# TensorE's order in a selective-scan layer: contraction behind the pair, output products apart

## The chip, the cores and the metric

The kernel runs on one core of one Trainium2 chip. The metric is the device time of one execution in microseconds; every time below is in us unless marked ns. One execution was also taken by the hardware profiler, and all rows are from it.

## The reference

A residual layer on x of shape (4, 1024, 512). With d_inner 1024 and a state of 16 per channel it computes, cut to what matters:

```python
xr, gate = jnp.split(x @ W_in.T, 2, axis=-1)
xr = xr + t_emb[:, None, :]
xc = silu(conv4(xr) + b_conv)                       # causal, per channel
xn = layernorm(xc) * ln_g + ln_b
Bm, Cm, dt = jnp.split(xn @ W_xproj.T, 3, axis=-1)
dt = jnp.tanh(dt @ W_dt.T + b_dt) * 0.01
Ad = 1.0 + dt * (-jnp.tanh(A_log))
Bd = Bm * jnp.minimum(norm(xn), 1.0)
def step(h, ad, bd, xt, ct):
    h = jnp.clip(h * ad[:, :, None] + bd[:, :, None] * xt[:, None, :], -10.0, 10.0)
    return h, jnp.einsum('bd,bdh->bh', ct, h)
y = ys + D * xn
return x + (y * silu(gate)) @ W_out.T
```

## The kernel before

The sequence of 1024 tokens is cut into 32 chunks of 32 steps (T = 32). The scan is serial: each step is two VectorE instructions on 128 partitions (4 batches x 2 halves of the channels x 16 states) by 512 columns, a multiply-add that reads the step's input from a PSUM bank (L1119, writes w) and a clip in SBUF (L1124, writes g, eight buffers). Everything else of neighbouring chunks runs beside it, and each engine's order is written out by hand, without a scheduler. The function `one(k, kp)` of the TensorE program goes through steps t = 0 to 31 of chunk k and places work at each step by tests on t and by the tables at the head of the file:

- **pair** (`bring_pair`, L400): two products of bf16 parts, 64 rows each, that bring the inputs of two scan steps into two of four banks xb. The pair placed at an even step t serves steps t+2 and t+3 and waits until the multiply-adds before step t have read their banks.
- **contraction** (`contract`, L415): contracts the states of four steps with C into y_ps, in four column strips (tile_position). It waits for the clip of the last of the four. Before, it stands at steps 1, 5, 9, ...; the one at step 1 belongs to the chunk before.
- **y_turn** (L431): transposes the rows of y of 16 steps, at step 4 (second half of the chunk before) and step 27 (first half of this one).
- **output product** (`out_part`, L438): eight products of the chunk before into o_ps, at the steps of OUT_AT.
- **in-projection** (`in_quad`, L375): XR0_AT and XR1_AT place the four parts each of the two halves of the next chunks' xr (b_bank), GATE0_AT and GATE1_AT those of the gate (a_bank, b_bank).
- **to_channels** (L484): transposes of normalised tokens for the D term into a_bank, half 0 at step 11, half 1 at step 21. **select** (L474, SEL): brings decays and C into a_bank, at step 17.
- to_tokens (L463), raw_stats (L452), x_transpose (L391) and turn_u (L491) for the chunks that come.

An engine takes its instructions in order, so a wait holds all that stands behind it. ScalarE (order in its own `one`) empties the banks: tap products from b_bank (`taps_of`, L716, 16 instructions a half), D products from a_bank (`times_d`, L736), decays (`decays`, L825 to L828), y_row (L677), y_sum (L686). a_bank and b_bank are each one bank, so the next user waits until ScalarE has emptied it. GpSimd does the convolution's sums (L234 to L242), layer norm's scale and shift, y_sum plus the D term (L1149) and the product with the gate (L1157). SyncE issues all DMAs.

The program lists 4 instructions for an in_quad in float32; in the trace each float32 matmul is two. The steps named below are those of the code; the chunks with all parts of the work are k = 1 to 28.

Of the kernel before, what the change touches and what calls it, by code (L numbers as in the profile page):

```python
# [37 lines left out]
XK = XROWS * 4 * B  # L38


XR0_AT, XR1_AT, OUT_AT = (5, 6, 7, 8), (14, 15, 16, 18), (10, 11, 12, 15, 18, 19, 20, 22)
GATE0_AT, GATE1_AT = (23, 24, 26, 27), (28, 30, 31, 31)

V_BCONV, V_G, V_B, V_D, V_TEMB, V_ALL = TAPS, TAPS + 1, TAPS + 2, TAPS + 3, TAPS + 4, TAPS + 4 + B
# [38 lines left out]
def build(nc, x, vec, w_in, w_out, w_bc, w_dtx, w_dt, nvec, sel, ident, perm, mask, out):  # L83
    with ExitStack() as ctx:
# [127 lines left out]
        def at(k, which):  # L212

            return isinstance(k, int) and k == which

        def has(k, lo, hi):

            return lo <= k <= hi if isinstance(k, int) else True
# [141 lines left out]
        def _(pe):  # L360
            def open_a(k, place):
                n = job_a(k, place)
                if not isinstance(n, int) or n >= 1:
                    pe.wait_ge(a_free, n)
# [69 lines left out]
            def out_part(k, jh):  # L434

                if jh == 0:
                    pe.wait_ge(gated, k * 2 + 2)
                mm = pe.matmul(o_ps[:, :], yg[:, B * jh:B * jh + B, :], w_out_s[:, jh, :],  # L438
                               start=(jh == 0), stop=(jh == NT - 1))
                if jh == NT - 1:  # L440
                    mm.then_inc(o_full, 1)
# [37 lines left out]
            def to_channels(k, np_, h):  # L479

                open_a(k, (A_BK0, A_BK1)[h])
                pe.wait_ge(x_ready, k * 2 + (3 + h))
                for j in range(4):
                    mm = pe.transpose(a_bank[:, P * j:P * j + P], x_tok[np_][h][:, P * j:P * j + P], order_s[:, :])  # L484
                mm.then_inc(a_full, 1)
# [33 lines left out]
            def chunk_zero():  # L519

                x_transpose(-3, A_XT)
                channel_rows()
                pe.wait_ge(xt_ready, 1)
                pe.wait_ge(first_loaded, FIRST * DMA)
                project_in(b_bank, b_full, 0)
                pe.wait_ge(proj_loaded, PROJ * DMA)
                for jh in range(NT):
                    mm = pe.matmul(o_ps[:, 32 * jh:32 * jh + 32], w_dtx_s[:, jh, :], w_dt_s[:, :], start=True, stop=True)
                mm.then_inc(w_dt_made, 1)
                pe.wait_ge(second_loaded, SECOND * DMA)  # L530
                project_in(y_ps, early_full[1], 1)
                x_transpose(-2, A_XT)
                weight_sums()

            def chunk_one():

                to_tokens(-2, 0)
                to_tokens(-2, 1)
                raw_stats(-2)
                pe.wait_ge(xt_ready, 2)  # L540
                pe.wait_ge(rows_ready, 4)
                project_in(xb[0], early_full[0], 0)
                project_in(xb[1], early_full[1], 1)
                select(-1, 0)
                turn_u(-2)
# [31 lines left out]
            def one(k, kp):  # L577
                if at(k, -3):
                    chunk_zero()
                    return  # L580
                if at(k, -2):
                    chunk_one()
                    return
                if at(k, -1):
                    chunk_two()
                    return
                np_ = (kp + 1) % 2
                scan, back = has(k, 0, NCH - 1), has(k, 1, NCH)
                front1, front2a, front2b = has(k, 0, NCH - 4), has(k, 0, NCH - 3), has(k, 0, NCH - 2)
                for t in range(T):  # L590
                    if t % 2 == 0:
                        p = t // 2 + 1
                        if p < PAIRS and scan:
                            bring_pair(k, kp, p)
                        if p == PAIRS and front2b:
                            for part in range(SPLIT):
                                pe.wait_ge(xs_loaded[part], (k + 2) * (XS_DMAS[part] * DMA))
                            pe.wait_ge(uw_loaded, (k + 2) * (UW_DMAS * DMA))
                            bring_pair(k + 1, np_, 0)
                    if t == 1 and back:  # L600
                        contract(k - 1, SLOTS - 1)
                    if t % 4 == 1 and t > 1 and scan:
                        contract(k, t // 4 - 1)
                    if t == 1 and front2a:
                        to_tokens(k, 0)
                        to_tokens(k, 1)
                    if t == 2 and front2a:
                        raw_stats(k)
                    if t == 3 and front1:
                        x_transpose(k, A_XT)  # L610
                    if t == 4 and back:
                        y_turn(k - 1, 1)
                    if t == 6 and front2b:
                        x_transpose(k, A_XG)
                    if t in XR0_AT and front1:
                        s = XR0_AT.index(t)
                        if s == 0:
                            open_b(k, B_XR0)
                            pe.wait_ge(xt_ready, k + 4)
                        in_quad(b_bank, b_full, x_t, 0, 0, s)  # L620
                    if t in OUT_AT and back:
                        out_part(k - 1, OUT_AT.index(t))
                    if t == 11 and front2b:
                        to_channels(k, np_, 0)
                    if t == 17 and front2b:
                        select(k, np_)
                    if t in XR1_AT and front1:
                        s = XR1_AT.index(t)
                        if s == 0:
                            open_b(k, B_XR1)  # L630
                        in_quad(b_bank, b_full, x_t, 1, 0, s)
                    if t == 21 and front2b:
                        to_channels(k, np_, 1)
                    if t in GATE0_AT and front2b:
                        s = GATE0_AT.index(t)
                        if s == 0:
                            open_a(k, A_GATE0)
                            pe.wait_ge(xg_ready, k + 2)
                        in_quad(a_bank, a_full, x_g, 0, DI, s)
                    if t == 27 and scan:  # L640
                        y_turn(k, 0)
                    for s in range(4):
                        if GATE1_AT[s] == t and front2b:
                            if s == 0:
                                open_b(k, B_GATE1)
                            in_quad(b_bank, b_full, x_g, 1, DI, s)
                    if t == 31 and front2a:
                        turn_u(k)
# [606 lines left out]
```

## Time and profile before

| | |
|---|---|
| median of 3 runs | 1522.62 (1520.76 to 1523.3) |
| profiled execution, its own time | 1522.12 |
| its span, first to last instruction | 1520.3 |
| TensorE busy | 1446.5, 95% |
| VectorE busy | 1395.5, 92% |
| ScalarE busy | 970.5, 64% |
| GpSimd busy | 892.4, 59% |
| mean granted TensorE clock | 0.973 |

Busy time is that of the instructions; what an engine waited for is told by the idle time before an instruction, with the one that ended it. Start times in the timeline let one read how long a group holds TensorE: from its start to the start of the next group. The ends of matmuls are modelled and overlap the next group's start.

### The profile page before, as it was taken

The numbers are of one execution on the slowest core, as the hardware profiler recorded it, in microseconds if no ns is written. First come the engines' busy times: TensorE is split into PE (matmuls) and PEld (weight loads), VectorE is DVE, ScalarE is ACT, GpSimd is POOL, SyncE is SP. The second block draws the span as 40 slices with busy tenths as digits, with TensorE's granted clock in tenths as the row PEclk, the third lists the DMA queues.
The fourth block names the chain that finished last, engine by engine and source line by source line (L and its number), as shares of the span: only waits on it lengthen the run. The fifth ranks groups of instructions, "written<-read, shape, count | busy, mean of one in ns | idle before, by whom it ended". The sixth has DMA issues, their size and how long they took to land.

```text
span 1520.3 us, 31050 instructions
## 1 busy us (share of the span) xinstructions
PE 1446.5 (95%) x9824; PEld 878.7 (58%) x9824; DVE 1395.5 (92%) x2540; ACT 970.5 (64%) x2439; POOL 892.4 (59%) x777
## 2 busy tenths in 40 slices
PE   6689999999999999999999999999999999999885
PEld 6665665566666555666655566665556666554331
DVE  4599999999999999999999999999999999999993
ACT  5776666676766667676676766667676676765110
POOL 2156666667666666766666676666667666665111
PEclk8799999999999999999999999999999999999986
DMA  6333332333332233333223333332333333323300
GB/s 211 71 59 72 72 69 67 72 81 66 79 78 68 66 69 80 67 79 80 67 66 68 82 68 76 82 68 66 67 84 66 76 84 68 69 61 75 71 15 21
DMA packets 159936, 110.46 MB, mean 73 GB/s; under 512 B 74864, under 2 KB 142704, under 8 KB 159744
## 3 DMA queue, kind: packets, MB, share of 16 engines
q1 hardware_dynamic: 159872, 109.73, 32.3%
q8 instruction: 25, 0.41, 0.1%
q14 instruction: 39, 0.32, 0.1%
HBM read 32.10 MB, written 8.39 MB: 27 GB/s over the span
## 4 chain that ended last, share of the span: by engine, by line
DVE 73%; PE 15%; issue 8%; ACT 3%; DMA 0%; POOL 0%; POOLq 0%; SPq 0%; DVEq 0%; ACTq 0%
DVE w L1119 38%; DVE g L1124 30%; PE b_bank L375 4%; PE y_ps L415 2%; PE xb L400 2%; PE a_bank L375 2%; ACT taps L716 2%; PE o_ps L438 1%; PE o_ps L452 1%; DVE u L1019 1%; PE a_bank L391 1%; PE o_ps L514 0%; DVE var L989 0%; PE o_ps L431 0%; ACT d_xn L736 0%
## 5 line engine op out<-in xcount | busy, mean ns | idle before, releaser
L1119 DVE SCALAR_TENSOR_TENSOR w<-g,par,xb 128x512 f32<-128x512 f32 x1024 | 765.3, 747 | 36.5 <-PE xb L400 0.5
L1124 DVE TENSOR_SCALAR g<-w 128x512 f32<-128x512 f32 x1024 | 551.5, 539 | 25.8
L415 PE MATMUL y_ps<-g,cw 128*32 128x512 f32 x2048 | 278.0, 615 | 5.3 <-DVE g L1124 5.1
L438 PE MATMUL o_ps<-w_out_s,yg 128*128 128x512 f32 x512 | 276.6, 636 | 3.4 <-POOL yg L1157 3.4
L375 PEld LDWEIGHTS b_bank<-x_t,w_in_s 128*128 128x128 f32 x1920 | 236.7, 193 | 71.0 <-issue 70.8
L716 ACT ACTIVATE taps<-b_bank,vec_s 128x128 f32<-128x128 f32 x960 | 253.3, 412 | 34.3 <-PE b_bank L375 34.3
L234 POOL TENSOR_TENSOR cv<-taps 128x512 f32<-128x512 f32 x61 | 73.5, 1205 | 339.2 <-ACT xc L709 278.6
L375 PE MATMUL b_bank<-x_t,w_in_s 128*128 128x128 f32 x1920 | 261.6, 283 | 0.0
L400 PE MATMUL xb<-xs,uw 64*128 64x512 bf16 x1024 | 225.1, 436 | 21.1 <-DVE w L1119 20.8
L400 PEld LDWEIGHTS xb<-xs,uw 64*128 64x128 bf16 x1024 | 73.1, 139 | 213.7 <-DVE w L1119 102.0
L237 POOL TENSOR_TENSOR cv<-cv,taps 128x512 f32<-128x512 f32 x122 | 153.2, 1256 | 9.6
L1149 POOL TENSOR_TENSOR y_sum<-y_sum,d_xn 128x512 f32<-128x512 f32 x64 | 87.7, 1371 | 116.4 <-ACT y_sum L686 116.4
L375 PEld LDWEIGHTS a_bank<-x_g,w_in_s 128*128 128x128 f32 x1024 | 123.0, 193 | 43.5 <-ACT d_xn L736 27.4
L375 PE MATMUL a_bank<-x_g,w_in_s 128*128 128x128 f32 x1024 | 140.8, 287 | 4.5 <-issue 1.9
L375 PE MATMUL b_bank<-x_g,w_in_s 128*128 128x128 f32 x1024 | 131.0, 281 | 0.0
L709 ACT ACTIVATE xc<-cv 128x512 f32<-128x512 f32 x61 | 69.3, 1136 | 91.3 <-POOLq L245 91.0
L375 PEld LDWEIGHTS b_bank<-x_g,w_in_s 128*128 128x128 f32 x1024 | 119.0, 191 | 14.3 <-issue 14.3
L252 POOL TENSOR_TENSOR x_tok<-x_tok,g_row 128x512 f32<-128x512 f32 x60 | 88.1, 1468 | 53.6 <-ACT x_tok L797 53.6
L438 PEld LDWEIGHTS o_ps<-w_out_s,yg 128*128 128x128 f32 x512 | 81.9, 193 | 62.2 <-issue 58.4
L1157 POOL TENSOR_TENSOR yg<-y_sum,gate 128x512 f32<-128x512 f32 x64 | 84.6, 1321 | 12.2 <-ACTq L762 8.7
L415 PEld LDWEIGHTS y_ps<-g,cw 128*32 128x32 f32 x2048 | 40.5, 108 | 84.4 <-issue 54.8
L736 ACT ACTIVATE d_xn<-a_bank,vec_s 128x128 f32<-128x128 f32 x256 | 75.9, 425 | 15.7 <-PE a_bank L484 15.7
(117 smaller groups left out, 1700.2 us busy)
## 6 DMA issues: line engine op xcount, KB each, us to landing
xs<-parts SPq DMA_DIRECT2D x512, 128.0 KB
x_in<-x_d SPq DMA_DIRECT2D x32, 256.0 KB
x_gin<-x_d SPq DMA_DIRECT2D x32, 256.0 KB
uw<-u_turned SPq DMA_DIRECT2D x512, 4.0 KB
x_res<-x_d SPq DMA_DIRECT2D x32, 256.0 KB
out_d<-o_sb SPq DMA_DIRECT2D x32, 256.0 KB
w_in_s<-w_in_d SPq DMA_DIRECT2D x4, 512.0 KB, 7.5
w_in_s<-w_in_d SPq DMA_DIRECT2D x1, 2048.0 KB, 15.6
```

The lines of the kernel that those rows point to most:

```text
L237: eng.tensor_tensor(rows, rows, tp[:, :, tap, :, tap:tap + T], ALU.add).then_inc(step, 1)
L252: eng.tensor_tensor(x_tok[kp][h][:, :], x_tok[kp][h][:, :], g_row[:, h, :], ALU.mult).then_inc(ln_step, 1)
L375: mm = pe.matmul(bank[:, TOK * s:TOK * s + TOK], w_in_s[:, c, col0 + chan(jh):col0 + chan(jh) + P], src[:, c, :], start=(c == 0), stop=(c ...
L400: mm = pe.matmul(xb[(2 * p + r) % XB][:, :], uw[kp][64 * r:64 * r + 64, :, p], xs[kp][64 * r:64 * r + 64, p, :], start=True, stop=True)
L415: mm = pe.matmul(y_ps[32 * c:32 * c + 32, :], cw[grp][:, 32 * s:32 * s + 32], g[:, t % RING, :], start=(r == 0), stop=(r == 3), tile_posit ...
L438: mm = pe.matmul(o_ps[:, :], yg[:, B * jh:B * jh + B, :], w_out_s[:, jh, :], start=(jh == 0), stop=(jh == NT - 1))
L716: last = act.activation(taps[quad][:, d, tap, :, HIST:HIST + T], bank[:, TOK * d:TOK * d + TOK].rearrange("p (b t) -> p b t", b=B), ACT.Co ...
L736: last = act.activation(d_xn[np_][:, 2 * j + h, :], a_bank[:, P * j:P * j + P], ACT.Copy, scale=vec_s[:, 2 * j + h, V_D:V_D + 1])
L1119: dve.scalar_tensor_tensor(out=w[:, :], in0=g[:, (t - 1) % RING, :], scalar=par[kp][:, 0, t:t + 1], in1=xb[t % XB][:, :], op0=ALU.mult, op ...
L1124: dve.tensor_scalar(g[:, t % RING, :], w[:, :], LIM, -LIM, ALU.min, ALU.max).then_inc(clipped, 1)
L1149: pool.tensor_tensor(y_sum[:, :, :], y_sum[:, :, :], d_xn[kp][:, :, :].rearrange("p a (b t) -> p (a b) t", t=T)[:, :, sl], ALU.add).then_i ...
L1157: pool.tensor_tensor(yg[:, :, sl], y_sum[:, :, :], gate[kp][:, :, :].rearrange("p a (b t) -> p (a b) t", t=T)[:, :, sl], ALU.mult).then_in ...
```

## The change

The contraction moves from steps 1, 5, 9, ... to steps 0, 4, 8, ..., directly behind that step's pair. Of the second half of xr, the last part moves from step 18 to 17. The fourth output product moves from step 15 to 14, and at every step the output product now stands behind the other work of that step, in front of the gate's. select moves from step 17 to 16, ahead of that step's in-projection, and to_channels of half 1 from step 21 to 18.

```diff
-XR0_AT, XR1_AT, OUT_AT = (5, 6, 7, 8), (14, 15, 16, 18), (10, 11, 12, 15, 18, 19, 20, 22)
+XR0_AT, XR1_AT, OUT_AT = (5, 6, 7, 8), (14, 15, 16, 17), (10, 11, 12, 14, 18, 19, 20, 22)
@@
-                    if t == 1 and back:
+                    if t == 0 and back:
                         contract(k - 1, SLOTS - 1)
-                    if t % 4 == 1 and t > 1 and scan:
+                    if t % 4 == 0 and t > 0 and scan:
                         contract(k, t // 4 - 1)
@@
-                    if t in OUT_AT and back:
-                        out_part(k - 1, OUT_AT.index(t))
                     if t == 11 and front2b:
                         to_channels(k, np_, 0)
-                    if t == 17 and front2b:
+                    if t == 16 and front2b:
                         select(k, np_)
                     if t in XR1_AT and front1:
@@
-                    if t == 21 and front2b:
+                    if t == 18 and front2b:
                         to_channels(k, np_, 1)
+                    if t in OUT_AT and back:
+                        out_part(k - 1, OUT_AT.index(t))
```

TensorE's order at steps 4 and 5, between the pair of step 4 and that of step 6, before:

```order
L400 MATMUL xb<-xs,uw 128x512 x2
L431 MATMUL o_ps<-perm_s,y_row 128x128 x4
L415 MATMUL y_ps<-g,cw 32x512 x4
L375 MATMUL b_bank<-x_t,w_in_s 128x128 x4
L400 MATMUL xb<-xs,uw 128x512 x2
```

and the same place now:

```order
L400 MATMUL xb<-xs,uw 128x512 x2
L415 MATMUL y_ps<-g,cw 32x512 x4
L431 MATMUL o_ps<-perm_s,y_row 128x128 x4
L375 MATMUL b_bank<-x_t,w_in_s 128x128 x4
L400 MATMUL xb<-xs,uw 128x512 x2
```

The contraction has moved ahead of y_turn, so that y_turn and the in-projection follow each other.

TensorE's order from behind the pair of step 16 to the pair of step 22, before:

```order
L375 MATMUL b_bank<-x_t,w_in_s 128x128 x4
L415 MATMUL y_ps<-g,cw 32x512 x4
L474 MATMUL a_bank<-order_s,bcd 32x32 x8
L400 MATMUL xb<-xs,uw 128x512 x2
L438 MATMUL o_ps<-w_out_s,yg 128x512
L375 MATMUL b_bank<-x_t,w_in_s 128x128 x4
L438 MATMUL o_ps<-w_out_s,yg 128x512
L400 MATMUL xb<-xs,uw 128x512 x2
L438 MATMUL o_ps<-w_out_s,yg 128x512
L415 MATMUL y_ps<-g,cw 32x512 x4
L484 MATMUL a_bank<-order_s,x_tok 128x128 x4
L400 MATMUL xb<-xs,uw 128x512 x2
```

and the same place now:

```order
L415 MATMUL y_ps<-g,cw 32x512 x4
L474 MATMUL a_bank<-order_s,bcd 32x32 x8
L375 MATMUL b_bank<-x_t,w_in_s 128x128 x8
L400 MATMUL xb<-xs,uw 128x512 x2
L484 MATMUL a_bank<-order_s,x_tok 128x128 x4
L438 MATMUL o_ps<-w_out_s,yg 128x512 x2
L400 MATMUL xb<-xs,uw 128x512 x2
L415 MATMUL y_ps<-g,cw 32x512 x4
L438 MATMUL o_ps<-w_out_s,yg 128x512
L400 MATMUL xb<-xs,uw 128x512 x2
```

The in-projection's last two parts stand together behind the selection, and the D term's transposes (L484) are one pair earlier. The orders of VectorE, ScalarE, GpSimd and SyncE are unchanged.

## Rows read from the trace of the kernel before

**Rows 1.** Busy time by stretch: its length, then each engine (instructions), clock, DMA.

```profile
core 0: us, PE busy (x) PEld busy (x) DVE busy (x) ACT busy (x) POOL busy (x), PEclk, DMA share, GB/s
173.98:216.94 42.96, 42.89 (x298) 25.57 (x297) 41.05 (x76) 29.09 (x76) 27.96 (x25) 1.00 0.34 73
216.94:260.77 43.83, 43.76 (x305) 26.44 (x304) 41.92 (x75) 30.35 (x78) 28.92 (x26) 1.00 0.33 75
...
437.89:1278.26 840.37, 838.38 (x5798) 508.03 (x5797) 803.92 (x1426) 578.16 (x1464) 548.66 (x476) 1.00 0.34 73
```

**Rows 2.** Groups on VectorE, 437.89 to 1278.26: busy, mean ns | idle before.

```profile
L1119 DVE SCALAR_TENSOR_TENSOR w<-g,par,xb 128x512 f32<-128x512 f32 x609 | 455.2, 747 | 21.6 <-DVE g L1124 0.2
L1124 DVE TENSOR_SCALAR g<-w 128x512 f32<-128x512 f32 x608 | 332.6, 547 | 15.0
```

**Rows 3.** Timeline of TensorE, steps 4 to 7 of a chunk: start, busy time, group.

```profile
799.44 0.66 PE L431 MATMUL o_ps<-perm_s,y_row 128*128 128x128 f32 x4
800.02 1.07 PE L415 MATMUL y_ps<-g,cw 128*32 128x512 f32 x8
801.02 1.16 PE L375 MATMUL b_bank<-x_t,w_in_s 128*128 128x128 f32 x8
802.11 0.44 PE L400 MATMUL xb<-xs,uw 64*128 64x512 bf16 x2
802.48 0.66 PE L391 MATMUL a_bank<-ident_s,x_gin 128*128 128x128 f32 x4
802.98 1.95 PE L375 MATMUL b_bank<-x_t,w_in_s 128*128 128x128 f32 x16
```

**Rows 4.** Timeline of TensorE, steps 12 and 16 to 22 of that chunk.

```profile
810.03 0.44 PE L400 MATMUL xb<-xs,uw 64*128 64x512 bf16 x2
...
815.66 0.43 PE L400 MATMUL xb<-xs,uw 64*128 64x512 bf16 x2
...
818.24 0.44 PE L400 MATMUL xb<-xs,uw 64*128 64x512 bf16 x2
818.61 1.12 PE L438 MATMUL o_ps<-w_out_s,yg 128*128 128x512 f32 x2
819.57 1.05 PE L375 MATMUL b_bank<-x_t,w_in_s 128*128 128x128 f32 x8
820.46 1.02 PE L438 MATMUL o_ps<-w_out_s,yg 128*128 128x512 f32 x2
821.42 0.43 PE L400 MATMUL xb<-xs,uw 64*128 64x512 bf16 x2
...
823.83 0.66 PE L484 MATMUL a_bank<-order_s,x_tok 128*128 128x128 f32 x4
824.42 0.43 PE L400 MATMUL xb<-xs,uw 64*128 64x512 bf16 x2
824.79 1.12 PE L438 MATMUL o_ps<-w_out_s,yg 128*128 128x512 f32 x2
825.97 1.16 PE L375 MATMUL a_bank<-x_g,w_in_s 128*128 128x128 f32 x8
```

**Rows 5.** Timeline of TensorE at step 0 of the second chunk.

```profile
130.51 0.44 PE L400 MATMUL xb<-xs,uw 64*128 64x512 bf16 x2
...
131.87 0.66 PE L463 MATMUL b_bank<-ident_s,xc 128*128 128x128 f32 x4
```

**Rows 6.** Timeline of ScalarE, the same chunk as rows 4; idle time in brackets.

```profile
820.66 4.23 ACT L716 ACTIVATE taps<-b_bank,vec_s 128x128 f32<-128x128 f32 x16 [1.05 <-PE b_bank L375]
824.67 1.25 ACT L736 ACTIVATE d_xn<-a_bank,vec_s 128x128 f32<-128x128 f32 x4
```

**Rows 7.** Timeline of VectorE, clips of steps 7 and 11 of that chunk.

```profile
802.38 1.19 DVE L1124 TENSOR_SCALAR g<-w 128x512 f32<-128x512 f32 x1
...
808.58 0.60 DVE L1124 TENSOR_SCALAR g<-w 128x512 f32<-128x512 f32 x1
```

**Rows 8.** Timeline of GpSimd, the same chunk.

```profile
802.02 1.27 POOL L1149 TENSOR_TENSOR y_sum<-y_sum,d_xn 128x512 f32<-128x512 f32 x1 [2.83 <-ACT y_sum L686]
...
830.26 1.11 POOL L234 TENSOR_TENSOR cv<-taps 128x512 f32<-128x512 f32 x1 [9.73 <-ACT xc L709]
```

## The prediction

> **What bounds the kernel now.** I read the stretch 437.89 to 1278.26 us first: 19 whole chunks of 32 steps (608 clips) in 840.37 us, so 44.23 us a chunk. TensorE is busy 838.38 of 840.37 us at full granted clock [rows 1]; VectorE shows 803.92, and its two scan groups show only 21.6 and 15.0 us idle before 609 and 608 instructions, about 35 and 25 ns each, the plain step from one instruction to the next [rows 2]. So both engines are full and neither seems to wait. What tells them apart is which one's durations can give. On TensorE start-to-start times repeat to 0.01 us wherever the neighbours are the same; 44.1 us of work per chunk doesn't shrink. On VectorE the multiply-add is always 0.75 us, but the clip (L1124) has a mean of 547 ns [rows 2] and takes 1.19 us at 802.38 and 0.60 at 808.58 [rows 7]: at 802.38 GpSimd had begun a 1.27 us addition at 802.02 [rows 8], and the clip ended 0.28 us after it. Those GpSimd operations start when ScalarE releases them (2.83 us idle, ended by y_sum [rows 8]), and ScalarE follows TensorE's banks. VectorE thus stretches until it keeps TensorE's pace. The second scan chunk, 173.98 to 216.94 us, shows what it can do while TensorE isn't yet the later one: 42.96 us [rows 1]. The bound is TensorE's instruction stream, and each 0.1 us per chunk taken out of it should appear in the end time until VectorE's own pace is reached.
>
> **How an order can cost time on TensorE.** I take start to next start. Full-array groups run into each other freely; between them and a pair (64x512) or a contraction (128*32) something is lost. Eight in-projection instructions take 0.89 us between two output products (819.57 to 820.46 [rows 4]) and 1.09 between a contraction and a pair (801.02 to 802.11 [rows 3]): 0.20 for entry and exit. Four transposes (as TensorE matmuls) take 0.58 and 0.59 us where they stand alone (799.44 to 800.02 [rows 3], 823.83 to 824.42 [rows 4]) and 0.50 where full-array work follows (802.48 to 802.98 [rows 3]): exit 0.09, so entry is about 0.11 for the in-projection. A pair with a contraction right behind it takes 1.36 us together (130.51 to 131.87 [rows 5]), no more than a pair (0.37, 818.24 to 818.61 [rows 4]) and a contraction (1.00, 800.02 to 801.02 [rows 3]) apart. So a contraction directly behind its pair costs nothing extra, and what counts is the number of full-array blocks.
>
> **The change, part by part.**
> Step 4: before, y_turn, contraction, in-projection are two blocks; now the contraction follows the pair and y_turn runs into the in-projection. One exit and one entry go: 0.09 + 0.11 = 0.20 us.
> Steps 8, 12, 24, 28: the contraction changes places with one block; the same number of blocks, 0. Step 0 doesn't move.
> Steps 10 and 11: output product, transposes, output product in one block in place of both products first: 0.
> Steps 16 to 22. Step 16 takes in eight more in-projection instructions inside one block: 815.66 to 818.24 is 2.58 [rows 4], now 2.58 + 0.89 = 3.47. Step 18 loses them (818.24 to 821.42, 3.18) and gets the transposes of the D term at its front: 0.50 with the entry, less the product's own entry of 0.10: 3.18 - 0.89 + 0.40 = 2.69. Step 20 loses the transposes (821.42 to 824.42, 3.00): 3.00 - 0.59 = 2.41. Together 8.57 against 8.76: 0.19 less.
> One transition isn't in the trace, selection to in-projection. Its nearest rows are the entry (0.11) and exit (0.09 to 0.11) above, which I have counted once. Should it be free, 0.2 more is saved per chunk; should it cost once more, 0.1 is lost. I take the middle, being a change of array shape as the others are.
> The wait at step 22: the output product at 824.79 takes until 825.97, 1.18 us, where an equal one takes 0.96 (818.61 to 819.57 [rows 4]): 0.22 us waiting for a_bank, which ScalarE's D products leave at 824.67 + 1.25 = 825.92 [rows 6]. They follow 16 tap products that waited for the in-projection's second half (1.05 us idle, ended by b_bank [rows 6]). That half now ends 3.47 us after 815.66 instead of 4.80: 1.33 us earlier, while TensorE itself comes only 0.19 us earlier. The selection ends some 1.1 us earlier too, so decays and y_row don't stand in the way. The wait goes, with 0.9 us to spare: 0.22 us.
> Sum: 0.20 + 0.19 + 0.22 = 0.61 us per chunk.
>
> **What the moved steps could delay.** The contraction now waits for a clip 0.37 us after its pair, and all TensorE work queues behind it. Its pair starts late enough: at step 12, the tightest in this chunk, the pair is at 810.03 [rows 4], so the contraction at 810.40, and its clip ended at 808.58 + 0.60 = 809.18 [rows 7]; 1.2 us to spare. In the first two scan chunks TensorE isn't late, and some of these waits will show; VectorE decides there. The in-projection's first half ends one contraction (1.0 us) later at step 8; its tap products start 0.8 us later, and the chain behind them on ScalarE stops anyway before the selection, which TensorE brings only 1.1 us earlier than now. y_turn ends one contraction later; ScalarE takes it up behind a table load that ends after that. VectorE's, ScalarE's, GpSimd's and SyncE's own orders stay as they are.
>
> **The sum.** The moves act fully in 28 chunks, the second to the 29th: 28 x 0.61 = 17.1 us. I take off 0.3 because the first of them is set by VectorE, and 0.5 because VectorE will follow TensorE at a larger distance at the end (it must give up less stretching). 16.3 us: the profiled execution, 1522.12 us with a span of 1520.3, becomes 1505.8, its span 1504.0; the median of the runs, 1522.62, becomes 1506.3. I say 1506.
>
> By a rule the sum would be smaller. The Trainium skill, TensorEngine Tiling (Array Packing), section "Key Properties", says that a change of tiling mode drains TensorE. By that rule, with one price for every change, pair to contraction would cost like the others; the trace shows no such cost at 130.51.
>
> **Rivals.**
> 1. *Pair to contraction isn't free in the steady chunks.* The row at 130.51 is of an early chunk. If each change of shape costs 0.10, the two blocks saved bring only 0.1 each: 0.20 + 0.22 = 0.42 per chunk, 11.8 us, 1511. Against it: the same 1.36 us holds a contraction's whole run. 7%. (This is what the rule of the Trainium skill's page TensorEngine Tiling (Array Packing) would do here.)
> 2. *VectorE takes over.* It needs 43.62 us per chunk. It did 42.96 in the chunk of [rows 1], but 43.83 in the next, with clips stretched by GpSimd while TensorE was already close. GpSimd's convolution, whose first addition now starts at 830.26 [rows 8], moves over 1 us earlier and can fall before another clip. At 43.83 the gain is 0.40 per chunk, 11 us: 1511 to 1512. For my forecast speaks that these stretches shrink as VectorE falls behind TensorE, so a pace exists between 42.96 and 44.23 at which both meet. 22%.
> 3. *Slower.* The same mechanism at full price: the convolution's first addition starts about 0.4 us before a clip in each chunk, as the one at 802.02 does. That clip takes 1.19 instead of 0.62 us, 0.57 more, and the stretches at steps 4 and 7 don't relax. VectorE's chunk is 44.80 and the kernel 28 x 0.57 = 16 us slower, 1539. It decides from where VectorE's own chunk passes 44.23, 0.6 us above what it needs for the forecast. 6%.
> 4. *No difference*: the 0.22 us wait comes back at another bank and rival 2 takes the rest. 3%.
>
> **How the numbers follow.** Forecast 1506 with 62%, its own range 1503 to 1509 (the transition at the selection gives 5.6 us down at most, where VectorE would have to do 43.4, and 2.8 up; the tail of three chunks, set by VectorE and its chance meetings with GpSimd, 1 us each way). Rivals 1 and 2 reach to 1515 with their own spread. Range 1501 to 1514. A measurement tells 0.2%, 3 us, from no change. Faster by more: 62 + 7 + 22, less 2 for their tails: 0.89. Within 0.2%: 0.04. Slower: 0.07.
>
> **What would show it.** In the profile after, at the same steps: y_turn into in-projection in 0.50 us; pair and contraction 1.36; steps 16 to 22 8.57 us; the output product before the gate's first half 0.96 instead of 1.18 us; a chunk of 43.62 us with TensorE busy in all but 0.1 of it; the clip's mean near 528 ns instead of 547. Wrong if TensorE shows idle time before L415 ended by VectorE's clip, or before L400 ended by L1119, in the middle chunks; then VectorE is the bound.

## The result and the profile after

| | before | after |
|---|---|---|
| median | 1521.84 (1520.76 to 1523.30, 4 runs) | 1510.34 (1509.88 to 1511.43, 4 runs) |
| span of the profiled execution | 1520.3 | 1508.1 |
| one chunk, mean of 19 in the middle | 44.23 | 43.70 |

The ratio is 0.9924, with an interval of 0.9911 to 0.9936: the change saves 11.5 us, 12.2 by the spans. The forecast was 1506, the range 1501 to 1514. The time lies in that range, but outside the forecast's own 1503 to 1509, and nearer to rival 2 (1511 to 1512) than to the forecast.

The page of the kernel after, parts 1, 4 and 5 (columns of part 5: busy, mean ns | idle before, who ended it):

```profile
PE 1427.5 (95%) x9824; PEld 874.9 (58%) x9824; DVE 1385.9 (92%) x2540; ACT 974.1 (65%) x2439; POOL 897.8 (60%) x777
...
DVE 79%; PE 9%; issue 9%; ACT 1%; POOL 1%; DMA 0%; POOLq 0%; SPq 0%; DVEq 0%; ACTq 0%
...
L1119 DVE SCALAR_TENSOR_TENSOR w<-g,par,xb 128x512 f32<-128x512 f32 x1024 | 765.0, 747 | 37.2 <-PE xb L400 1.4
L1124 DVE TENSOR_SCALAR g<-w 128x512 f32<-128x512 f32 x1024 | 541.8, 529 | 25.8
L415 PE MATMUL y_ps<-g,cw 128*32 128x512 f32 x2048 | 277.1, 613 | 8.3 <-DVE g L1124 6.4
...
L400 PE MATMUL xb<-xs,uw 64*128 64x512 bf16 x1024 | 225.8, 438 | 24.3 <-DVE w L1119 23.7
```

The multiply-add kept its 747 ns; the clip fell to 529 ns on average, and nothing else on VectorE gave. The same stretches as in [rows 1], of the kernel after (chunks 2 and 3, then the stretch of 840.37 us in the middle):

```profile
core 0: us, PE busy (x) PEld busy (x) DVE busy (x) ACT busy (x) POOL busy (x), PEclk, DMA share, GB/s
175.41:218.84 43.43, 43.43 (x308) 26.66 (x307) 41.53 (x75) 30.41 (x77) 29.12 (x26) 1.00 0.35 75
218.84:262.32 43.48, 43.48 (x308) 26.72 (x307) 41.57 (x75) 30.50 (x77) 29.13 (x26) 1.00 0.35 76
...
437.89:1278.26 840.37, 838.11 (x5877) 514.07 (x5876) 803.75 (x1444) 588.06 (x1478) 557.11 (x480) 1.00 0.34 74
```

The clip's group in that stretch (as in [rows 2]):

```profile
L1124 DVE TENSOR_SCALAR g<-w 128x512 f32<-128x512 f32 x616 | 327.0, 531 | 15.2
```

Its mean is 531 ns instead of 547. TensorE is busy 838.11 us here and 838.38 before. By this row nobody could tell that anything changed hands: TensorE is idle for 0.12 us a chunk, as the prediction had asked of a kernel that TensorE bounds. Start times can tell. The timeline of TensorE after, steps 4 and 5 (as [rows 3]):

```profile
792.29 0.44 PE L400 MATMUL xb<-xs,uw 64*128 64x512 bf16 x2
792.85 1.07 PE L415 MATMUL y_ps<-g,cw 128*32 128x512 f32 x8
793.85 0.66 PE L431 MATMUL o_ps<-perm_s,y_row 128*128 128x128 f32 x4
794.34 1.06 PE L375 MATMUL b_bank<-x_t,w_in_s 128*128 128x128 f32 x8
795.33 0.44 PE L400 MATMUL xb<-xs,uw 64*128 64x512 bf16 x2
```

and steps 12, 13 and 16 to 22 (as [rows 4]):

```profile
803.25 0.44 PE L400 MATMUL xb<-xs,uw 64*128 64x512 bf16 x2
803.62 1.07 PE L415 MATMUL y_ps<-g,cw 128*32 128x512 f32 x8
804.62 1.12 PE L438 MATMUL o_ps<-w_out_s,yg 128*128 128x512 f32 x2
805.76 0.43 PE L400 MATMUL xb<-xs,uw 64*128 64x512 bf16 x2
...
808.97 0.43 PE L400 MATMUL xb<-xs,uw 64*128 64x512 bf16 x2
809.33 1.06 PE L415 MATMUL y_ps<-g,cw 128*32 128x512 f32 x8
810.21 0.31 PE L474 MATMUL a_bank<-order_s,bcd 128*32 128x32 f32 x16
810.45 2.05 PE L375 MATMUL b_bank<-x_t,w_in_s 128*128 128x128 f32 x16
812.43 0.44 PE L400 MATMUL xb<-xs,uw 64*128 64x512 bf16 x2
...
815.11 0.44 PE L400 MATMUL xb<-xs,uw 64*128 64x512 bf16 x2
...
817.53 0.44 PE L400 MATMUL xb<-xs,uw 64*128 64x512 bf16 x2
817.90 1.13 PE L438 MATMUL o_ps<-w_out_s,yg 128*128 128x512 f32 x2
818.86 1.05 PE L375 MATMUL a_bank<-x_g,w_in_s 128*128 128x128 f32 x8
```

y_turn now takes 0.49 us in front of the in-projection (793.85 to 794.34). Pair and contraction take 1.37 together (803.25 to 804.62), the sum of the two apart: a pair takes 0.36 to 0.37 us to the next start whatever follows it. Steps 16 to 21 take 8.56 us (808.97 to 817.53); the output product at 817.90 takes 0.96 instead of 1.18. All as forecast. Two places are not: at 792.29 the contraction comes 0.56 behind its pair instead of 0.37, and the output product at 804.62 holds TensorE until 805.76, 1.14 us, where 1.05 to 1.06 is usual. VectorE at these places:

```profile
790.49 0.88 DVE L1124 TENSOR_SCALAR g<-w 128x512 f32<-128x512 f32 x1
791.40 0.75 DVE L1119 SCALAR_TENSOR_TENSOR w<-g,par,xb 128x512 f32<-128x512 f32 x1
792.19 0.43 DVE L1124 TENSOR_SCALAR g<-w 128x512 f32<-128x512 f32 x1
...
804.95 0.75 DVE L1119 SCALAR_TENSOR_TENSOR w<-g,par,xb 128x512 f32<-128x512 f32 x1
```

The contraction starts 0.23 us after the clip's end (792.62), the pair 0.06 after the multiply-add's (805.70). TensorE now waits for VectorE. In the mean of 20 middle chunks the pair of step 14 starts 1.08 us after the multiply-add that it waits for before the change, and 0.06 after it.

From pair to next pair, the mean of 20 middle chunks, worked out from the start times (the last column is an experiment told below, in which TensorE never waits):

| steps | before | after | with three copies |
|---|---|---|---|
| 0, 1 | 2.492 | 2.496 | 2.447 |
| 4, 5 | 3.044 | 2.945 | 2.847 |
| 12, 13 | 2.422 | 2.500 | 2.426 |
| 16 to 21 | 8.760 | 8.568 | 8.566 |
| 22, 23 | 2.643 | 2.316 | 2.314 |
| the rest | 24.87 | 24.87 | 24.88 |
| chunk | 44.23 | 43.70 | 43.48 |

And where the span's 12.2 us come from, by the start of the first multiply-add of a chunk:

| | before | after | difference |
|---|---|---|---|
| to chunk 1's first step | 130.59 | 132.17 | +1.58 |
| chunks 1 to 3 | 130.18 | 130.15 | -0.03 |
| chunks 4 to 27 | 1061.75 | 1048.95 | -12.80 |
| chunk 28 to the end | 197.8 | 196.8 | -1.0 |

### The profile page after: what moved, and what is told of

Read it like the earlier page. It is cut to its first block, busy times and chain, and to the rows that moved or that the text cites. A ratio compares the mean times of both kernels' runs of the same rounds, so it can differ in the third digit from the quotient of the medians.

```text
span 1508.1 us, 31050 instructions
## 1 busy us (share of the span) xinstructions
PE 1427.5 (95%) x9824; PEld 874.9 (58%) x9824; DVE 1385.9 (92%) x2540; ACT 974.1 (65%) x2439; POOL 897.8 (60%) x777
## 4 chain that ended last, share of the span: by engine, by line
DVE 79%; PE 9%; issue 9%; ACT 1%; POOL 1%; DMA 0%; POOLq 0%; SPq 0%; DVEq 0%; ACTq 0%
DVE w L1119 42%; DVE g L1124 32%; PE b_bank L375 2%; PE xb L400 1%; PE y_ps L415 1%; PE o_ps L438 1%; PE a_bank L375 1%; DVE u L1019 1%; PE o_ps L452 1%; ACT taps L716 1%; DVE var L989 0%; PE o_ps L514 0%; DVE bcd_part L1005 0%; DMA vec_s<-vec_d 0%; DVE var L993 0%
## 5 line engine op out<-in xcount | busy, mean ns | idle before, releaser
L1124 DVE TENSOR_SCALAR g<-w 128x512 f32<-128x512 f32 x1024 | 541.8, 529 | 25.8
L438 PE MATMUL o_ps<-w_out_s,yg 128*128 128x512 f32 x512 | 273.0, 628 | 3.4 <-POOL yg L1157 3.4
L375 PEld LDWEIGHTS b_bank<-x_t,w_in_s 128*128 128x128 f32 x1920 | 230.6, 192 | 47.1 <-issue 44.9
L375 PE MATMUL b_bank<-x_t,w_in_s 128*128 128x128 f32 x1920 | 252.3, 280 | 0.7 <-ACT taps L716 0.7
L1149 POOL TENSOR_TENSOR y_sum<-y_sum,d_xn 128x512 f32<-128x512 f32 x64 | 92.1, 1439 | 170.1 <-ACT y_sum L686 170.1
L375 PEld LDWEIGHTS a_bank<-x_g,w_in_s 128*128 128x128 f32 x1024 | 126.3, 195 | 50.2 <-issue 49.5
L797 ACT ACTIVATE x_tok<-x_tok,shift,rstd 128x512 f32<-128x512 f32 x64 | 48.7, 807 | 71.6 <-DVE shift L999 71.4
L1157 POOL TENSOR_TENSOR yg<-y_sum,gate 128x512 f32<-128x512 f32 x64 | 84.4, 1319 | 12.2 <-POOL y_sum L1149 8.4
L254 POOL TENSOR_TENSOR x_tok<-x_tok,b_row 128x512 f32<-128x512 f32 x60 | 80.4, 1339 | 4.7
```

What stands on the lines that cost most here:

```text
L254: eng.tensor_tensor(x_tok[kp][h][:, :], x_tok[kp][h][:, :], b_row[:, h, :], ALU.add).then_inc(x_ready, 1)
L375: mm = pe.matmul(bank[:, TOK * s:TOK * s + TOK], w_in_s[:, c, col0 + chan(jh):col0 + chan(jh) + P], src[:, c, :], start=(c == 0), stop=(c ...
L1124: dve.tensor_scalar(g[:, t % RING, :], w[:, :], LIM, -LIM, ALU.min, ALU.max).then_inc(clipped, 1)
L1149: pool.tensor_tensor(y_sum[:, :, :], y_sum[:, :, :], d_xn[kp][:, :, :].rearrange("p a (b t) -> p (a b) t", t=T)[:, :, sl], ALU.add).then_i ...
L1157: pool.tensor_tensor(yg[:, :, sl], y_sum[:, :, :], gate[kp][:, :, :].rearrange("p a (b t) -> p (a b) t", t=T)[:, :, sl], ALU.mult).then_in ...
```

## The experiments

My theory: TensorE's stream was the bound, and 0.5 us of VectorE's slack per chunk was all there was; after the change VectorE, stretched by its meetings with GpSimd, sets the pace. The rival: TensorE is still the bound and the missing time is an operation that costs more than I counted.

**Less work for TensorE.** Both kernels with 1.34 us less TensorE work per chunk (two parts of the gate lack three of their four products; the diff is cut, `in_quad` makes only as many products as its last argument says). Every ratio from here on is to the kernel before as measured beside that run (medians of 1521.92, 1520.69 and 1520.43), so the medians of different experiments compare to 1 or 2 us only.

```diff
-                            in_quad(b_bank, b_full, x_g, 1, DI, s)
+                            in_quad(b_bank, b_full, x_g, 1, DI, s, KC if s < 2 else 1)
```

> The kernel before, with TensorE relieved: in the last two parts of the gate's second half (step 31) only one of the four products over the input channels is made, so 12 TensorE instructions of 0.112 us, 1.34 us per chunk, are gone and that part of the gate is not computed. Theory (TensorE's stream is the bound before): TensorE's 44.1 us per chunk fall to 42.8, VectorE takes over at 43.0 to 43.7, so 0.5 to 1.2 us per chunk, 12 to 25 us faster. Rival (VectorE with its clips stretched by GpSimd is the bound before): within 2 us of before.

> The changed kernel with the same relief of TensorE (1.34 us per chunk at step 31). Theory (after the change VectorE with GpSimd sets a chunk of 43.70 us, TensorE having 2.1 us to spare at step 2): within 4 us of the changed kernel. Rival (TensorE is still the bound after the change): the chunk falls to 43.0 or less, 18 us or more faster than the changed kernel.

Before with this edit: 1509.43, ratio 0.9913 (0.9896 to 0.993), 43.75 us a chunk. After with it: 1511.96, ratio to before 0.9926 (0.991 to 0.9943), 43.71 us. The stretch in the middle, of the kernel before with the edit:

```profile
437.89:1278.26 840.37, 828.30 (x5640) 489.96 (x5637) 803.81 (x1442) 578.86 (x1477) 557.19 (x481) 1.00 0.35 74
```

and of the kernel after with the edit:

```profile
437.89:1278.26 840.37, 816.28 (x5634) 487.31 (x5633) 803.66 (x1442) 585.76 (x1477) 557.47 (x480) 1.00 0.34 74
```

The groups of TensorE that wait there, in the kernel after with the edit:

```profile
L415 PE MATMUL y_ps<-g,cw 128*32 128x512 f32 x1232 | 164.1, 604 | 5.4 <-DVE g L1124 3.9
L400 PE MATMUL xb<-xs,uw 64*128 64x512 bf16 x616 | 134.9, 435 | 18.7 <-DVE w L1119 16.0
```

Before, 1.34 us less work gave 0.48 us a chunk and then stopped at 43.75. After, it gave nothing: these two groups have 24.1 us of idle time, ended mostly by VectorE. So TensorE was the bound, VectorE is now, and its pace of 43.7 is reached from either order. The rival falls. The 12.5 us that the kernel before gained are the least of the 12 to 25 expected.

**The parts alone.** The contraction's move on the kernel before, and all of the change but that move (the first diff; the second kernel has the rest of the change's diff):

```diff
-                    if t == 1 and back:
+                    if t == 0 and back:
                         contract(k - 1, SLOTS - 1)
-                    if t % 4 == 1 and t > 1 and scan:
+                    if t % 4 == 0 and t > 0 and scan:
```

> Only the contraction moves (steps 0, 4, 8, ...); all else as before. Theory (full-array blocks are counted, pair to contraction is free): step 4 saves 0.20 us. Steps 20 and 21 merge into one block, 0.15 less, but the wait for a_bank at step 22 grows by the same 0.15, since ScalarE follows the in-projection's end at step 18, which stays. At step 17 the selection no longer follows the contraction, about 0.1 more. About 0.1 us per chunk, 2 to 5 us faster than before. Rival (each part brings its own share, so this one most of the change's 0.53 us per chunk): 10 us or more faster.

> All but the contraction's move: in-projection's last part at step 17, selection at 16, D term's transposes at 18, output products behind; the contraction stays at steps 1, 5, 9, ... Theory: the wait for a_bank at step 22 goes (0.22 us) and the transposes join a block (0.15 less at step 20, 0.05 more gained at 18), but the contraction at step 17 now cuts the in-projection in two (0.20 more) and the selection no longer follows it (0.1 more). About 0.1 us per chunk, 0 to 5 us faster than before. Rival (shares add up): 5 to 8 us faster.

The contraction alone: 1518.84, ratio 0.9993 (0.9984 to 1.0002), 44.20 us a chunk. The rest alone: 1520.04, ratio 0.9999 (0.999 to 1.0008), 44.04 us. Neither can be told from no change, together they bring 11.5 us. The first brings less than the 2 to 5 us expected, 0.03 us a chunk instead of 0.1; for it the trace says why (groups of TensorE in 437.89 to 1278.26, contraction alone):

```profile
L375 PE MATMUL a_bank<-x_g,w_in_s 128*128 128x128 f32 x608 | 83.0, 285 | 4.4 <-ACT d_xn L736 4.4
```

With y_turn and the in-projection together TensorE reaches the gate's part earlier, and ScalarE's D products, whose place is set by the in-projection's second half, have not emptied a_bank: 4.4 us over 19 chunks, where the same group in the kernel before has 1.2. By start times steps 4 and 5 take 2.845 us as forecast, 0.20 less, but steps 16 to 23 take 11.57 instead of 11.40 (0.17 more, where 0.1 was expected). The second part moves just that half forward. And alone that part pays too: by start times it takes the 0.33 us out of steps 22 and 23, but its steps 16 and 17 last 3.80 us instead of 3.47, since the contraction at step 17 now cuts the in-projection into two blocks; 0.19 a chunk remains. So each part needs the other, and their gains don't add. In its profile chunks 4 to 27 take 4.7 us less than before, but chunks 1 to 3 take 1.5 more (131.7 against 130.2) and the start 1.2, so that the span is 1.7 shorter, too little to be told in the medians.

**GpSimd's amount of work.** In both kernels the bias of the convolution is added on 32 of 512 columns, on GpSimd alone (the rest of the bias is left out; the diff is cut):

```diff
+            some = 1 if has(c, 3, NCH) else 16
-            eng.tensor_tensor(flat, flat, conv_bias[:, 4 * quad:4 * quad + 4, :].rearrange("p a b -> p (a b)").unsqueeze(2)
+            eng.tensor_tensor(flat[:, 0:some, :], flat[:, 0:some, :],
```

> The kernel before, with GpSimd relieved: its last addition of each convolution half (the bias, 1.04 us, two per chunk) is made on 32 of 512 columns only, so most of the bias is left out. Theory (TensorE is the bound before): within 2 us of before, the chunk still 44.2 us, the mean clip unchanged, since VectorE stretches elsewhere. Rival (VectorE is the bound before): two clips per chunk lose about 0.17 us each, 0.34 x 28 = 9 us faster.

> The changed kernel with the same relief of GpSimd (bias added on 32 of 512 columns only). Theory (VectorE is the bound after the change): 0.17 us or more per shortened addition, 0.34 x 28 = 9 us faster than the changed kernel, until TensorE's 43.6 us per chunk stop it, so 3 to 9 us. Rival (TensorE is still the bound): within 2 us of the changed kernel.

Both missed. Before with it: 1525.93, ratio 1.0024 (1.0014 to 1.0034), 4 us slower. After with it: 1526.95, ratio to before 1.0029 (1.0018 to 1.0041): less work on GpSimd made the changed kernel 16 us slower, 44.22 us a chunk. The timeline of GpSimd in the changed kernel with it, at step 17 of a chunk:

```profile
773.50 0.24 POOL L243 TENSOR_TENSOR cv<-cv,conv_bias 128x32 f32<-128x32 f32 x1
773.98 2.46 POOL L262 TENSOR_TENSOR rem<-x_tok,parts 128x512 f32<-128x512 f32 x2 [0.24 <-POOL cv L243]
```

and that of VectorE at the same place:

```profile
773.34 0.75 DVE L1121 SCALAR_TENSOR_TENSOR w<-g,par,xb 128x512 f32<-128x512 f32 x1
774.12 1.30 DVE L1126 TENSOR_SCALAR g<-w 128x512 f32<-128x512 f32 x1
```

The shorter addition lets the next operation (L262, L260 in the other kernels) begin 0.14 us before a clip, and that clip lasts 1.30 us where it lasts 0.71 after the change; the one at step 29 lasts 1.32 instead of 0.71. Others get shorter (0.43 instead of 0.80 at step 26), and 0.52 us a chunk is what remains. The same two long clips (1.30 at step 17, 1.32 at step 30) are in the kernel before with the edit. There VectorE's own pace comes just up to TensorE's: 44.29 us a chunk instead of 44.23, and the pair of step 14 starts 0.12 us behind its multiply-add instead of 1.08. Of the 2.0 us by which that profile's span is longer, 1.8 lie in chunks 1 to 3 (132.0 against 130.2). What counts here is not how long GpSimd works but how far ahead of a clip an operation begins. That is the mechanism of rival 3, at a place I hadn't looked at.

**GpSimd's place.** If so, time can be won by moving GpSimd instead. ScalarE gets useless copies of 128 columns ahead of the silu that releases GpSimd's convolution:

```diff
+                    for i in range(3):
+                        act.activation(idle[:, i, :], ident_s[:, :], ACT.Copy)
                     silu(k + 3, 0, cv)
```

> The changed kernel with one more ScalarE instruction, a copy of 128 columns to an unused tile (0.25 us), ahead of the convolution's first silu in each chunk up to 28, so GpSimd's convolution starts 0.25 us later. Its first addition now starts 0.59 us before the clip of step 26, which takes 0.80. Theory (VectorE is the bound and a clip waits for the GpSimd operation it meets): it will start 0.34 us before it, that clip takes 1.05, 0.25 us per chunk, 5 to 7 us slower than the changed kernel. Rival (TensorE or the sum of GpSimd's time is the bound): within 2 us of it.

> The same with three such copies (0.75 us). Theory: GpSimd's first addition then starts about 0.16 us after the clip of step 26 began instead of ahead of it; that clip takes 0.43 to 0.6 and the next ones up to 0.6, so no slower than the changed kernel and up to 3 us faster, though ScalarE does three times the extra work of the kernel with one copy. Rival (extra ScalarE work costs by its length): about three times the loss of one copy, 15 us or more slower than the changed kernel.

Three copies are busy for 13.3 us in 19 chunks, 0.70 us a chunk (the 1.5 us in an expectation further down is twice too much). One copy: 1516.28, ratio 0.9974 (0.9964 to 0.9983), 5 us slower than the change without it by the spans, 6 by the medians, as expected; the clip of step 26 lasts 0.94 to 0.97 us, somewhat less than the 1.05 expected. Three copies: 1504.33, ratio 0.9892 (0.9877 to 0.9907), 5 us faster by the spans and 6 by the medians, more than the 3 us that I had expected at most. The convolution's first addition in the kernel after, on GpSimd's timeline:

```profile
778.52 1.11 POOL L234 TENSOR_TENSOR cv<-taps 128x512 f32<-128x512 f32 x1 [7.42 <-ACT xc L709]
```

and the clip of step 26 that it meets, on VectorE's:

```profile
779.11 0.80 DVE L1124 TENSOR_SCALAR g<-w 128x512 f32<-128x512 f32 x1
```

The same addition with three copies:

```profile
819.45 1.10 POOL L235 TENSOR_TENSOR cv<-taps 128x512 f32<-128x512 f32 x1 [8.48 <-ACT xc L710]
```

and the clip that it meets there, of step 27:

```profile
820.23 0.61 DVE L1127 TENSOR_SCALAR g<-w 128x512 f32<-128x512 f32 x1
```

The clip's group in 437.89 to 1278.26, with three copies:

```profile
L1127 DVE TENSOR_SCALAR g<-w 128x512 f32<-128x512 f32 x618 | 324.1, 524 | 15.2
```

and the busy times of that stretch:

```profile
437.89:1278.26 840.37, 840.37 (x5897) 516.24 (x5895) 803.67 (x1452) 603.28 (x1547) 561.27 (x483) 1.00 0.34 75
```

The addition now falls behind the start of the clip of step 26, which is back at 0.43 us, and begins 0.78 us ahead of the clip of step 27. By the means of 20 middle chunks the clips of steps 26 and 27 together take 0.98 instead of 1.32 us and that of step 0 0.43 instead of 0.55, while those of steps 1 to 3 take 0.19 more and those of steps 28 to 31 0.04 more. That is 0.22 us a chunk in all, as by the clip's means (32 times 531 - 524 ns) and by the periods (43.70 - 43.48). VectorE gets ahead (the pair of step 14 starts 0.44 us behind its multiply-add), and TensorE is busy in all of the stretch: the bound again, at 43.48 us. This is the stream of the last column of the table above.

**The copies elsewhere.** On the kernel before; on the changed kernel with the last two parts of the gate made from one of four products; with chunk 0 in the order of before; and that order of chunk 0 without copies (the diff is of the order of chunk 0 and is cut; `xr1` stands in for XR1_AT):

```diff
+                old = at(k, 0)
+                late, xr1 = (1, (14, 15, 16, 18)) if old else (0, XR1_AT)
-                    if t % 4 == 0 and t > 0 and scan:
+                    if t % 4 == late and t > late and scan:
-                    if t == 16 and front2b:
+                    if t == (17 if old else 16) and front2b:
-                    if t == 18 and front2b:
+                    if t == (21 if old else 18) and front2b:
```

> The kernel before with the three copies of 128 columns (about 1.5 us of ScalarE work) ahead of the convolution's first silu, as in the run that made the changed kernel 6 us faster. My theory: in the kernel before TensorE's stream sets the chunk (44.23 us, PE busy 838.38 of 840.37), so where GpSimd's operations meet the clips costs it nearly nothing: within 2 us of the kernel before (1519 to 1523), chunk period 44.1 to 44.25. Rival (VectorE sets the pace in both kernels, and the delay frees it in both): it gains as in the changed kernel, 5 us or more, period below 44.05.

> The changed kernel with the three copies, and with the last two parts of the gate's second half made from one of their four products (0.67 us each less of TensorE, 1.34 us per chunk; that part of the computation is left out). With the copies TensorE's stream is again without a gap (busy 840.37 of 840.37 in 437.89:1278.26) at 43.475 us per chunk. My theory: VectorE's floor with this alignment lies only a little below, since the clip still has a mean of 524 ns and VectorE is idle for little: the period falls by 0.1 to 0.4 us to 43.1 to 43.4, the time by 3 to 11 us to 1493 to 1501. Rival (TensorE alone is the bound by far): the full 1.34 us per chunk, 37 us, to about 1467. Rival (VectorE is at its floor already): no change, 1503 to 1505.

> The changed kernel, but chunk 0 runs in the order of the kernel before (contraction one step after the pair, in-projection part at step 18, selection at 17, transposes at 21). In the changed kernel the scans of chunk 1 start 1.58 us later than before, though those of chunk 0 start 1.17 earlier: in chunk 0 two clips (steps 14 and 25) take 1.21 and 1.15 us instead of 0.44. My theory: with the old order chunk 0's scan start and its meetings with GpSimd are those of before, chunk 1 starts 0.8 to 1.6 us earlier, and the whole takes 0.5 to 1.6 us less than the changed kernel (1508.7 to 1509.8). Rival (the head is taken up again by TensorE's or VectorE's pace in chunks 1 to 3): no change.

> The changed kernel with the three copies and chunk 0 in the order of before. With the copies alone chunk 1's scans start at 131.19 us (with the changed kernel at 132.17, before at 130.59), one clip of chunk 0 still takes 1.19 us. My theory: chunk 1 starts 0 to 0.8 us earlier than with the copies alone, TensorE's stream of 43.475 us sets the rest: 1503.5 to 1504.5, the fastest of all or equal to it. Rival (the copies' delay puts chunk 0's old order badly against GpSimd): 1 to 2 us slower than the copies alone.

| | median | ratio to before | chunk |
|---|---|---|---|
| copies, before | 1520.09 | 1.0001 (0.9991 to 1.001) | 44.21 |
| copies, after, less TensorE work | 1511.67 | 0.9945 (0.9926 to 0.9964) | 43.78 |
| chunk 0 as before, after | 1509.26 | 0.9925 (0.9904 to 0.9945) | 43.70 |
| copies, chunk 0 as before, after | 1503.18 | 0.9889 (0.987 to 0.9908) | 43.48 |

The copies do nothing for the kernel before, as expected. And that isn't for want of a bad meeting. The convolution's first addition there (GpSimd's timeline)

```profile
829.89 1.11 POOL L235 TENSOR_TENSOR cv<-taps 128x512 f32<-128x512 f32 x1 [10.33 <-ACT xc L710]
```

begins 0.19 us ahead of the clip of step 28 (VectorE's timeline):

```profile
830.08 1.20 DVE L1127 TENSOR_SCALAR g<-w 128x512 f32<-128x512 f32 x1
```

In the kernel before without copies that clip lasts 0.61 to 0.65 us. So 0.6 us more at one clip of every chunk cost nothing, since TensorE was the bound; the clip of step 7 is shorter by about as much (0.61 to 0.76 instead of 1.17 to 1.40).

With less TensorE work the copies are worth less than with all of it, 1511.67 against 1504.33, and none of my three expectations has this. Its chunks last 43.34 and 44.28 us in turn. In the longer ones the convolution's first addition (GpSimd's timeline)

```profile
602.62 1.12 POOL L235 TENSOR_TENSOR cv<-taps 128x512 f32<-128x512 f32 x1 [7.99 <-ACT xc L710]
```

meets the clip of step 26 (VectorE's timeline) at the worst point, begun only 0.02 us ahead of it:

```profile
602.64 1.37 DVE L1127 TENSOR_SCALAR g<-w 128x512 f32<-128x512 f32 x1
```

In the shorter ones the clip of step 26 takes 0.43 to 0.45 us. My reading, not tried by a run of its own: TensorE's longer stream had held the engines at a good distance, and without it they fall into a bad one every second chunk.

Chunk 0's order does nothing, and what I expected of it failed, though 1509.26 is in the range that I gave: chunk 1's first multiply-add is at 132.22 instead of 132.17 us, although the clip of step 14 is back at 0.44 us from 1.21. The scans of chunk 0 simply began later, at 89.14 instead of 86.93. Over all fourteen profiles of this study chunk 1 begins between 129.35 and 134.03, and I see no pattern by edit in it, so the 1.58 us by which it is late after the change are not shown to be the change's. With the copies the old chunk 0 is at 1503.18, within the interval of the copies alone, and chunk 1 begins 0.26 us later than with them alone (131.45 against 131.19), not earlier. Three copies, with either chunk 0, give the fastest kernel of the study: 1504.33 and 1503.18, 16 to 17 us or 1.1% less than before.

## Why the prediction was right or wrong

- **TensorE was the bound, VectorE stretched to follow:** right, for chunks 4 to 27. Taking 1.34 us off TensorE alone brought the kernel before to 0.9913, no further.
- **Pair to contraction free, blocks count, steps 16 to 21 0.19 us shorter, selection to in-projection paid once:** right, to 0.01 us. Rival 1 falls. The prediction goes further and holds the same rows against the rule of the Trainium skill, TensorEngine Tiling (Array Packing), section "Key Properties", that a change of tiling mode drains TensorE. They don't speak against it: a pair takes 0.36 to 0.37 us to the next start before a contraction and before full-array work alike, no pair here is followed by another, and a drain may be part of those 0.37.
- **The wait at step 22, counted 0.22:** it goes, but brings 0.33. Behind the wait the first in-projection instruction took 0.213 us to the next start, as it does behind a pair; without the wait it takes 0.109. So a stall also costs the entry of what follows (0.213 in each of 19 chunks before, 0.109 in each of 19 after). The term was too small by 0.10. a_bank is free at 817.81 and wanted at 818.86, 1.05 us to spare (I had said 0.9).
- **Step 4, 0.20:** 0.197 where TensorE doesn't wait, 0.099 in the changed kernel. "1.2 us to spare" for the contraction's clip is read rightly (step 12 is the tightest; at step 4 it would be 2.3), but it was read with VectorE where it was before: these distances hold only as long as VectorE is ahead. At step 4 the contraction waits in every second chunk, and at step 14 the pair waits 0.08. The sentence on what would show the forecast wrong named just these two waits.
- **28 x 0.61 less 0.3 less 0.5 = 16.3:** mis-sized, measured 12.2 by the span. Per chunk 0.20 + 0.19 + 0.33 + 0.05 (a wait at steps 0 and 1 that I had missed), with roundings 0.75 by the periods, would have been TensorE's; VectorE let 0.53 of it through, 24 times. So the terms came out too small and what passed of them came out too large, and part of the one error hid the other. In chunks 1 to 3 VectorE had set the pace already: 0.03 us where I had put 1.5. I had written that for the first of them only. They take 130.1 to 130.5 us also with 1.34 us less TensorE work per chunk, before and after, and 131.8 to 132.0 with GpSimd's additions shortened. So the 42.96 us that I took for VectorE's own pace was one chunk of these (the third scan chunk, not the second), with meetings of its own. The last chunks gave 1.0, and the start took 1.6, which no run ties to the change.
- **Rival 2, VectorE takes over:** this is what happened, at 43.70 instead of its 43.83, and here the forecast's mechanism failed. Its step was "these stretches shrink as VectorE falls behind TensorE, so a pace exists between 42.96 and 44.23 at which both meet", and with it a chunk of 43.62 us with TensorE as the bound. They shrank from 547 to 531 ns and stopped 0.2 us a chunk short of what TensorE could do; with 1.34 us less TensorE work the chunk stayed at 43.71. That 1510.34 still lies in 1501 to 1514 is because the range was drawn to take in rivals 1 and 2, to which I had given 7 and 22%.
- **Rival 3, slower by a clip that meets the convolution:** the mechanism is real, the place was wrong in the changed kernel. There the first addition begins 0.59 us ahead of a clip, 0.80 us long. With less GpSimd work it was L262 that came 0.14 us ahead of a clip, and with one copy the convolution again (0.43 us ahead of the clip of step 26); this cost 16 and 5 to 6 us.

## What to carry to other kernels

Where two engines are both full and one of them stretches, the saving on the other is worth only what the stretching one can give back; measure its floor by taking plain work off the bound, before counting blocks. The floor isn't one number, as it hangs on how the engines fall together: here 43.7 us a chunk, 43.34 and 44.28 in turn, or 44.2, with nothing changed for VectorE itself. Where a VectorE scan like this one is the bound, when GpSimd's operations begin can matter more than how long they are: try moving them by steps of some 0.2 us, also with work that does nothing. A busy share doesn't show such a change of hands here (838.38 and 838.11); start-to-start times and one run with less work can.

## What the runs showed of the hardware

A clip (float32, 128x512, SBUF to SBUF) that begins while a GpSimd tensor operation runs, and has more than 0.2 us of it still ahead, ends 0.28 to 0.29 us after that operation, though alone it lasts 0.43. The fourteen profiles have 7359 such clips, and the start and end times give 0.279 to 0.294 us for all of them. From the rows shown here, which are rounded to 0.01:

| kernel | GpSimd's operation ends | clip begins, lasts | ends behind it by |
|---|---|---|---|
| before | 802.02 + 1.27 = 803.29 | 802.38, 1.19 | 0.28 |
| after | 778.52 + 1.11 = 779.63 | 779.11, 0.80 | 0.28 |
| three copies | 819.45 + 1.10 = 820.55 | 820.23, 0.61 | 0.29 |
| copies, less TensorE work | 602.62 + 1.12 = 603.74 | 602.64, 1.37 | 0.27 |

The multiply-add, which reads one operand from PSUM, lasts 0.75 us through all of it, also at 791.40 and 804.95; none of the 1024 in any of the profiles is longer. The wait is in the clip's duration and never in an idle time. The Trainium skill, SBUF — State Buffer, section "SBUF: two separate sides", says that VectorE and GpSimd share one pair of ports under an exclusive lock: a VectorE operation takes it in a 2-port mode, or with two SBUF inputs against a GpSimd operation that reads SBUF, and whichever starts first keeps it for its whole instruction. The clip's rows agree with that, with 0.28 us on top, and so does the multiply-add, one of whose two tensor inputs is in PSUM; whether the clip runs in a 2-port mode is not shown by a run. The clip waits only where the GpSimd operation is first. At step 18 a clip and an operation (L260) begin within 0.01 us of each other, 348 times in the fourteen profiles, and there the clip lasts only 0.41 to 0.42 us and the operation 1.42 to 1.44. In the kernels with the shortened additions, where it begins elsewhere, the operation takes 1.34 to 1.35. So a clip lasts longest where it begins right behind an operation (1.37), and less the later in the operation it begins; and 16 us hung on 0.8 us being taken off two GpSimd additions a chunk.
